# Three tiles of edges from each group's own first edge, in place of four aligned tiles, in the count table of a graph kernel

## The diff under test

DEPTH goes from four tiles to three, and a group starts at an edge that is a multiple of 32, not of 128, so that 384 edges cover it. The two numbers of each edge (code and column), which VectorE read before from two arrays with a column per aligned tile, are packed side by side by ScalarE, stored in DRAM (`pair_tab`), and loaded group by group from a start in a register. The loads of ten blocks are issued in the layer norm block and the others ten blocks ahead. The code shift is done once for the groups of a block. To find the starts, the window block counts which 32-edge parts have ended before each group; `ended` is float16 now and seven small links on one partition are added.

```diff
-DEPTH = 4
-RING = 2 * DEPTH
+DEPTH = 3
+RING = 8
+GRAIN = 32
+EARLY = 10
...
+        def load_pairs(sp, b):
+            if b >= 4:
+                sp.wait_ge(s_cl[b % 4], loaded(b - 4))
+            edges = pair_tab.rearrange("c p j a -> (c p j) a")
+            for k, at in enumerate(edge_starts(sp, FIRST_W[b], BLOCK_W[b])):
+                sp.dma_start(pairs_in[:, FIRST_W[b] + k, :, :].rearrange("p t a -> p (t a)"),
+                             edges[bass.ds(at, DEPTH * P), :].rearrange("(p t) a -> p (t a)", t=DEPTH)
+                             ).then_inc(s_cl[b % 4], 16)
...
-        def shift_codes(dve, first, los):
+        def shift_codes(dve, b):
+            first, many = FIRST_W[b], BLOCK_W[b]
+            dve.wait_ge(s_cl[b % 4], loaded(b))
             dve.wait_ge(built.pair, first * DEPTH + 1)
-            for k, lo in enumerate(los):
-                dve.tensor_scalar(rel[:, k, :], code_t[:, bass.ds(lo, DEPTH)], win_f[:, bass.ds(first + k, 1)], None,
-                                  ALU.subtract).then_inc(s_rel, 1)
+            dve.tensor_tensor(rel[:, 0:many, :], pairs_in[:, first:first + many, :, 0],
+                              win_f[:, first:first + many].unsqueeze(2).to_broadcast([P, many, DEPTH]), ALU.subtract
+                              ).then_inc(s_rel, 1)
+            dve.wait_ge(s_rel, b + 1)
...
-                dve.tensor_scalar(other[:, s, :], iota_c[:, :], col_t[:, bass.ds(lo + j, 1)], None, ALU.is_equal
+                dve.tensor_scalar(other[:, s, :], iota_c[:, :], pairs_in[:, w, j, 1:2], None, ALU.is_equal
                                   ).then_inc(built.pair, 1)
...
+                        sp.wait_ge(s_pa, 2)
+                        sp.dma_start(pair_tab[c0:c1, :, :, :].rearrange("c p j a -> p c (j a)"),
+                                     pack.rearrange("p c j a -> p c (j a)")).then_inc(s_ms, 16)
+                        sp.wait_ge(s_ms, 48)
...
+                        act.copy(pack[:, :, :, 0], cut(codeq)).then_inc(s_pa, 1)
+                        act.wait_ge(s_f, 9)
+                        act.copy(pack[:, :, :, 1], cut(colq)).then_inc(s_pa, 1)
...
-                c.link(dve.tensor_tensor(ended, last.unsqueeze(2).to_broadcast([P, CT, NTW]), starts, ALU.is_lt))
+                for g in range(PARTS_T):
+                    c.link(dve.tensor_tensor(ended[:, g, :, :], ends[:, :, g:g + 1].to_broadcast([P, CT, NTW]), starts,
+                                             ALU.is_lt))
...
+                c.link(dve.tensor_scalar(edge0, PS[0:1, 7, 0:NTW], float(GRAIN), None, ALU.mult))
...
+                c.link(dve.tensor_copy(edge_i[:, :], edge0))
...
-                pe.wait_ge(s_w, 2)
+                for g in range(PARTS_T):
+                    pe.wait_ge(s_w, g + 2)
+                    for c in range(CT):
+                        pe.matmul(PS[0:1, 7, 0:NTW], one_c, ended[:, g, c, :], start=(g == 0 and c == 0),
+                                  stop=(g == PARTS_T - 1 and c == CT - 1))
                 for c in range(CT):
-                    pe.matmul(PS[0:1, 5, 0:NTW], ones[:, 0:1], ended[:, c, :], start=(c == 0), stop=(c == CT - 1))
+                    pe.matmul(PS[0:1, 5, 0:NTW], one_c, ended[:, PARTS_T - 1, c, :], start=(c == 0), stop=(c == CT - 1))
...
+                for b in range(EARLY):
+                    load_pairs(sp, b)
...
+                    if b + EARLY < NBLK:
+                        load_pairs(sp, b + EARLY)
```

More of the change, by code:

```diff
@@ L77 @@
 KB = 5
-WLEN = 9600
+WLEN = 9604
 Build = namedtuple("Build", "free pair evicted")
@@ L145, in gnn_kernel @@
         dst_tab = dram("dst_tab", [CT, P, P], I16)
+        pair_tab = dram("pair_tab", [CT, P, P, 2])
         mask_tab = dram("mask_tab", [CT, P, MW])
@@ L188, in gnn_kernel @@
         rel = sb("rel", [P, 8, DEPTH])
+        edge_i = sb("edge_i", [1, NTW], I32)
         lo_i = sb("lo_i", [1, NTW], I32)
@@ L202, in gnn_kernel, with edge_starts @@
         starts_held = []
-        def tile_starts(dve, first, many):
+        def edge_starts(sp, first, many):
             if not starts_held:
-                starts_held.extend(dve.alloc_register(f"tiles{k}") for k in range(max(BLOCK_W)))
+                starts_held.extend(sp.alloc_register(f"edges{k}") for k in range(max(BLOCK_W)))
             regs = starts_held[0:many]
-            dve.load(regs, lo_i[0:1, bass.ds(first, many)])
-            return [dve.snap(r, min_val=0, max_val=T - DEPTH) for r in regs]
+            sp.load(regs, edge_i[0:1, bass.ds(first, many)])
+            return [sp.snap(r, min_val=0, max_val=T * P - DEPTH * P) for r in regs]
@@ new lines, in loaded @@
+        def loaded(b):
+            return 16 * sum(BLOCK_W[c] for c in range(b % 4, b + 1, 4))
+        def load_pairs(sp, b):
[6 more added lines that the diff above has]
+                             ).then_inc(s_cl[b % 4], 16)
@@ L213, in gnn_kernel @@
         built = Build(*[nc.alloc_semaphore(a) for a in ("pair_free", "pair_ready", "window_evicted")])
         s_rel = nc.alloc_semaphore("codes_shifted")
+        s_cl = [nc.alloc_semaphore(f"pairs_loaded{i}") for i in range(4)]
+        FIRST_W = [sum(BLOCK_W[0:b]) for b in range(NBLK + 1)]
+        pairs_in = work[:, 8192:8192 + NREAL * DEPTH * 2].rearrange("p (w t a) -> p w t a", w=NREAL, t=DEPTH)
         s_stored = [nc.alloc_semaphore(f"window_stored{i}") for i in range(KEPT_W)]
-        def shift_codes(dve, first, los):
+        def shift_codes(dve, b):
+            first, many = FIRST_W[b], BLOCK_W[b]
+            dve.wait_ge(s_cl[b % 4], loaded(b))
@@ L220, in shift_codes @@
             dve.wait_ge(built.pair, first * DEPTH + 1)
-            for k, lo in enumerate(los):
-                dve.tensor_scalar(rel[:, k, :], code_t[:, bass.ds(lo, DEPTH)], win_f[:, bass.ds(first + k, 1)], None,
-                                  ALU.subtract).then_inc(s_rel, 1)
-        def window_dve(dve, w, k, lo):
-            dve.wait_ge(s_rel, w + 1)
+            dve.tensor_tensor(rel[:, 0:many, :], pairs_in[:, first:first + many, :, 0],
+                              win_f[:, first:first + many].unsqueeze(2).to_broadcast([P, many, DEPTH]), ALU.subtract
+                              ).then_inc(s_rel, 1)
@@ L229, in window_dve @@
+            dve.wait_ge(s_rel, b + 1)
+        def window_dve(dve, w, k):
             dve.wait_ge(built.free, w * DEPTH + DEPTH)
@@ L595, in tile_tables @@
             cut_at = (c1 - c0) * P
-            s_f, s_tt, s_te, s_mk, s_ms, s_bb = (sem("rows_made"), sem("rows_turned"), sem("tiles_made"),
-                                                 sem("masks_made"), sem("masks_stored"), sem("base_spread"))
+            s_f, s_tt, s_te, s_mk, s_ms, s_bb, s_pa = (
+                sem("rows_made"), sem("rows_turned"), sem("tiles_made"), sem("masks_made"), sem("masks_stored"),
+                sem("base_spread"), sem("pairs_packed"))
+            pack = work[:, 8192:8192 + nc_ * P * 2].rearrange("p (c j a) -> p c j a", c=nc_, a=2)
             cols = slice(c0, c1)
@@ L682, in _ @@
                                      ).then_inc(s_ms, 16)
-                        sp.wait_ge(s_ms, 32)
+                        sp.wait_ge(s_pa, 2)
+                        sp.dma_start(pair_tab[c0:c1, :, :, :].rearrange("c p j a -> p c (j a)"),
+                                     pack.rearrange("p c j a -> p c (j a)")).then_inc(s_ms, 16)
+                        sp.wait_ge(s_ms, 48)
                         sp.sem_inc(passed, 1)
+                @block.scalar
+                def _(act):
+                    with when(act, flag):
+                        act.wait_ge(s_f, 5)
+                        act.copy(pack[:, :, :, 0], cut(codeq)).then_inc(s_pa, 1)
+                        act.wait_ge(s_f, 9)
+                        act.copy(pack[:, :, :, 1], cut(colq)).then_inc(s_pa, 1)
         tile_tables(0, CR)
@@ L691, in gnn_kernel @@
                                              sem("row_masks"), sem("row_masks_stored"), sem("x_zeroed"))
-        ended, begun = [stg[:, 1792 + i * CT * NTW:1792 + (i + 1) * CT * NTW].rearrange("p (c w) -> p c w", c=CT)
-                        for i in range(2)]
+        begun = stg[:, 1792:1792 + CT * NTW].rearrange("p (c w) -> p c w", c=CT)
+        PARTS_T = P // GRAIN
+        room = hT[:, :, :].rearrange("p k n -> p (k n)")
+        ended = room[:, T:T + PARTS_T * CT * NTW // 2].bitcast(F16).rearrange("p (g c w) -> p g c w", g=PARTS_T, c=CT)
+        ends = room[:, 4400:4400 + PARTS_T * CT].rearrange("p (c g) -> p c g", c=CT)
+        edge0, span_w = room[0:1, 4440:4440 + NTW], room[0:1, 4700:4700 + NTW]
+        one_c = iota_c[:, 1:2]
         hi, lo, many, upto, none, over = [stg[0:1, 5200 + 256 * i:5200 + 256 * i + NTW] for i in range(6)]
@@ L705, in _ @@
                 starts = win_f[:, 0:NTW].unsqueeze(1).to_broadcast([P, CT, NTW])
-                first, last = small[:, 51:51 + CT], small[:, 4:4 + CT]
-                c.link(dve.tensor_scalar(last, key[:, :, P - 1], float(NQ), None, ALU.mult))
```

(27 more changed lines are left out.)

## The program it belongs to

```python
h = jnp.maximum(_layernorm(x), 0.0)
# layer 0: attention, 8 edge types, 4 heads
feat_all = jnp.einsum('ni,rhid->rnhd', inputs, conv_weights)
feat_src_e, feat_dst_e = feat_all[edge_type, edge_src], feat_all[edge_type, edge_dst]
e = jax.nn.leaky_relu(sum(feat_src_e * attn_l) + sum(feat_dst_e * attn_r), 0.2)
alpha = softmax of e over the edges of one target
x = x + segment_sum(alpha[..., None] * feat_src_e, edge_dst) + h_bias
h = jnp.maximum(_layernorm(x), 0.0)
# layer 1: three rounds; here dst = edge_index[0] = src of above, and src = dst of above
h = h @ W_in + b_in
for l in range(3):
    agg = jax.ops.segment_sum(h[src], dst, num_segments=n) / deg
    h = jax.nn.relu(agg @ W_agg[l] + h @ W_self[l] + b_hid[l])
x = x + h @ W_out + b_out
```

## Baseline

| what | value |
|---|---|
| median of 3 runs | 2577.85 us |
| the profiled execution, its own time | 2581.03 us |
| its span | 2579.1 us |
| busy in the span: PE, DVE, ACT, POOL | 2143.6, 1384.5, 717.5, 576.9 us |
| mean granted TensorE clock | 0.89 of full |
| first code shift (L222), last pair comparison begins (L232) | 148.3, 599.3 us |
| last feature matmul begins (L1215) | 601.5 us |
| 300 to 500 us: PE busy, DVE busy, granted clock, DMA share | 196.25, 194.11 us, 1.00, 0.44 |
| SyncE's queue waits for an eviction (L251) before a store of a window (L257) | 363.8 us in 233 waits |
| barriers: window block begins, layer norm block begins (roughly) | 52, 80 us |
| DMA packets, bytes | 249540, 290.31 MB |

### Its profile

How to read it: one execution, slowest core, us unless ns; L and a number is a source line. 1 busy time by engine, 2 the same in 40 slices (tenths; PEclk the granted TensorE clock), 3 DMA queues, 4 the chain that set the end, 5 groups by cost and what they waited for, 6 DMA issues and landing times. The chain is left out here.

```text
span 2579.1 us, 29932 instructions
## 1 busy us (share of the span) xinstructions
PE 2143.6 (83%) x9258; PEld 1166.6 (45%) x9259; DVE 1384.5 (54%) x3828; ACT 717.5 (28%) x2133; POOL 576.9 (22%) x549
## 2 busy tenths in 40 slices
PE   2389999994576777767787649999989999999999
PEld 1243334432454545545555424444454444544445
DVE  5779999993466655655565538888821111101001
ACT  0144445441344454535544421010000000000000
POOL 3200000004476766757676000000000000000000
PEclk7599999997677787877777879999989999999999
DMA  5034444445344544535454233323222222233332
GB/s 148 16 99 150 153 147 156 155 155 176 90 130 123 149 132 122 149 106 158 119 146 118 56 109 92 92 72 92 65 89 82 88 87 82 87 111 103 120 99 81
DMA packets 249540, 290.31 MB, mean 113 GB/s; under 512 B 53330, under 2 KB 212247, under 8 KB 249111
## 3 DMA queue, kind: packets, MB, share of 16 engines
q1 hardware_dynamic: 195278, 181.12, 22.8%
q0 software_dynamic: 24192, 67.12, 10.0%
q10 hardware_dynamic: 29896, 39.99, 4.4%
HBM read 201.20 MB, written 86.96 MB: 112 GB/s over the span
## 5 line engine op out<-in xcount | busy, mean ns | idle before, releaser
L1905 PE MATMUL PS<-a_sb,y_sb 128*128 128x512 f16 (+2 forms) x4320 | 874.8, 363 | 43.7 <-DVE y_sb L1981 31.1
L1070 POOL DMA_INDIRECT work<-feat_tab,fidx_i x504 | 536.2, 1064 | 784.3 <-issue 652.9
L1905 PEld LDWEIGHTS PS<-a_sb,y_sb 128*128 128x128 bf16 (+1 forms) x4320 | 408.1, 98 | 510.2 <-issue 70.1
L1275 PE MATMUL PS<-work,stg 128*128 128x260 f32 x1008 | 329.4, 483 | 3.9 <-ACT work L1130 2.3
L1130 ACT ACTIVATE work<-work 128x64 f32<-128x64 f32 x1344 | 326.7, 332 | 5.9 <-issue 5.6
L233 DVE TENSOR_SCALAR side<-iota_c,col_t 128x512 f16<-128x512 f16 x940 | 324.1, 345 | 0.2
L243 PE MATMUL PS<-side 128*128 128x512 f16 x940 | 253.9, 383 | 20.2 <-DVE side L233 12.1
L1275 PEld LDWEIGHTS PS<-work,stg 128*128 128x128 f32 x1008 | 230.1, 240 | 73.3 <-issue 26.0
L1995 DVE TENSOR_TENSOR mean<-PS,rdeg 128x1024 f32<-128x1024 f32 (+1 forms) x24 | 27.2, 1134 | 416.0 <-PE PS L1905 415.7
L1847 ACT ACTIVATE hT<-mean,bh_c 128x512 f32<-128x512 f32 (+1 forms) x48 | 30.3, 678 | 789.5 <-DVE mean L1999 789.5
L232 DVE TENSOR_SCALAR side<-iota_c,rel 128x128 f16<-128x128 f16 x940 | 231.4, 246 | 0.0
(11 more groups left out here) (243 smaller groups left out, 1670.2 us busy)
## 6 DMA issues: line engine op xcount, KB each, us to landing
a_sb<-a_tab SPq DMA_DIRECT2D x126, 640.0 KB, 4.3
feat_tab<-stg ACTq DMA_DIRECT2D x120, 260.0 KB, 2.1
a_tab<-side SPq DMA_DIRECT2D x235, 128.0 KB, 1.7
stg<-dst_tab SPq DMA_DIRECT2D x42, 384.0 KB
work<-feat_tab,fidx_i POOLq DMA_INDIRECT x504
h_tab<-outs SPq DMA_DIRECT2D x42, 130.0 KB
h_tab<-outs SPq DMA_DIRECT2D x8, 520.0 KB, 3.4
stg<-h_tab SPq DMA_DIRECT2D x8, 520.0 KB
```

The source lines that it names most:

```text
L1070: pool.indirect_dma_start(out=ring[:, s, 0:FE], out_offset=None, in_=feat_tab[:, :], in_offset=bass.IndirectOffsetOnAxis(ap=idx, axis=0)). ...
L1275: mm = pe.matmul(PS[:, OUTS[j], 0:EXT], onehot[:, t, :], ring[:, j * U + t, 0:EXT], start=(t == 0), stop=(t == U - 1), skip_group_check=True)
L1905: mm = pe.matmul(SUMS(ug, n)[:, f, :], y_sb[l % 2][0:rows_of, kb, s, f * P:(f + 1) * P], a_sb[0:rows_of, load % SLOTS, kb % KB, 0:n], star ...
```

## Measured

The edit saved 2.7% of the run time.

The changed kernel takes 2502.91 us, the median of 10 runs (2495.77 to 2513.36), against 2576.99 us for the kernel before in its 10 runs: a ratio of 0.9726, 95% interval 0.9691 to 0.9761. The forecast was 2534 us. Of each kernel one execution was profiled; their spans are 2509.6 and 2579.1 us.

What follows compares the result with a forecast made beforehand. The prediction took TensorE as the bound left after the change: 2577.85 us, less 55 for a fourth of its pair matmuls, plus 11 for edge counting, table store and held-up window stores, made 2534 us, range 2508 to 2564.

Steps and rivals of the forecast that it cites:

- the fourth tile: In the pair and feature stage: dropping a fourth of TensorE's pair matmuls gains 55 us and no more.
- TensorE is the bound after the change: In the pair and feature stage: VectorE, at about 313 us, stops being the limit; TensorE, at 392 us, is left.
- TensorE's need, put at 448 us before and 392 after: Pair and feature stage: pair matmuls at 0.236 us, 940 then 705, plus feature records at 0.47 us each.
- VectorE at 438 us: Stage before the change: 940 pairs at 0.43 us plus 34 us of code shifts, of the stage's 453 us.
- the shifts were counted as work only: VectorE's 235 code shifts in the stage: 34.0 us before; 30 shifts of a block's groups replace them, some 10 us.
- the 9 us ahead of the stage: Before the stage: 7 us for counting 32-edge parts and seven small links, partly under other work; 2 us storing the pair table.
- the early loads: 78 loads ahead of the stage, about 0.4 us of issue each, 31 us, fit before er_tab's first store at 115.75 us.
- loads in the way of window stores: In the stage: tiny packets of later loads, 128 to a load, may hold up window stores now and then, 2 us.
- The strong case against: Loads clog the stores' queue: 2 us at each of 30 blocks, 30 us ahead, 2605 us in all; slower given 0.05.

## Looking back

### Why the prediction was wrong

**The main cause of the measured outcome.** The stage in which pairs and feature products are made went from 453 to 373 us. Before the change VectorE filled it: 940 pairs 0.426 us apart are 400 us, and the starts of blocks, with their register loads and eight small shifts, added 50. TensorE needed 408 us of its own. In a turn of two groups and a feature product the two were level, TensorE with 3.44 us and VectorE with 3.40, and the ring of pairs held just those two groups, so whatever held VectorE up at a block's start could not be made good. The change did two things that both count. It took the fourth tile away from both engines, and it took the register loads and all but one of the shifts out of VectorE's stream. With fixed starts and one shift a block, and four tiles kept, the stage fell by 36 us, to 417. The fourth tile gave the other 45. Put back on top of the changed kernel, where VectorE has slack, the reads made the stage 17.6 us longer. The shares hang on the order; the sum of 81 does not.

**Right: TensorE is the bound after the change.** VectorE waited 50 us for TensorE after it, and the profile shows no such wait before. Before it the two were close, as the prediction had it, but VectorE was the fuller one: making TensorE's fourth matmul of a group narrow gave 5.5 us, leaving VectorE's fourth pair out gave 25.5, and both gave 47.

**Wrong: TensorE's need, put at 448 us before and 392 after.** This is the step that failed. The prediction sized it from eight pair matmuls drawn 1.89 us long, 0.236 each, and four records of a feature product drawn 1.88 us long. Both runs were drawn to the modelled end of their last matmul, which overlaps the start of the next run by 0.17 us. From start to start they took 1.73 us (0.216 a matmul) and 1.71 (0.427 a record). TensorE needed 408 us before and 357 after. The prediction had VectorE at 438 us, and with 448 for TensorE took TensorE as the bound before as well; with 408, VectorE is the bound, and the gain runs from 453 us down to TensorE's 357 and what comes on top, not from 448 down to 392. The inflated 448 agreed with the measured 453, and so hid that 45 us of the stage were TensorE waiting. The Trainium skill's page "TensorE: Matmul & The Clock Gate", section "Step-by-step: what each phase is for", says that the drain of one matmul overlaps the next and gives 215.7 ns as the measured gap at 512 columns; this trace agrees, with 0.216 us. The same page's section "Back-to-back issue gap" also names 131 ns as sustained at 512 columns; no run here came near it.

**Wrong: the shifts were counted as work only.** The prediction gave the 34 us that the shifts are drawn to VectorE, took VectorE out of the bound and so gave nothing for their removal. The same row of the profile shows 20 us of idle time in front of them. From the last comparison of a block to the first of the next it was 1.9 us in the median, against 0.26 elsewhere, 50 us in all, and it fell on a ring without reserve.

**Right in size: the fourth tile.** 55 us were forecast for it, with 0.236 us a matmul; TensorE's need fell by 51 us (235 x 0.216), and 45 were left once late stores had taken 11 back and a few small holds had gone.

**Right in sum by luck: the 9 us ahead of the stage.** Forecast were 7 us for the longer count of edges, 2 for the store of the table and none for the early loads. The layer norm block began 3 us later. The loads did not fit ahead of the stores of er_tab, a table that the same queue writes before the stage: 78 of them took 59 us of SyncE's queue, not 31, and the first of these stores was issued at 144 us in place of 116. With 15 loads ahead in place of 78 the stage began at 150.0 us and not at 157.3.

**Right in kind, too small: loads in the way of window stores.** 2 us were forecast. Seven long turns cost 11 us, and with 63 more of the loads in the stage thirteen cost 18. The strong case against, that the loads clog the queue and cost 2 us at every block and 30 us ahead, did not come: the stalls were rare, and the last store of er_tab was issued 10 us later than before, and 7 us later than with 15 loads ahead. (Its sum was off, too: 2577.85 - 55 + 60 + 30 is 2613, not 2605.)

### What to carry to other kernels

Take an engine's need from start to start of long unbroken runs, never from a run's drawn length, above all when the sum happens to agree with what was measured. Read the idle time in a row of the profile along with its busy time. Where two engines run at one pace with a ring that holds only one turn, a small hold that recurs is paid in full, so look for the turns that take longer than the rest before costing the work itself. Small loads share a queue with stores that free buffers: moving them from one stage to the other (ten blocks ahead or two) only moved the cost here, 7 to 8 us from one side to the other.

### What the runs showed of the hardware that was not expected

- Loads of 128 pieces of 24 bytes with their starts from registers began 0.52 us apart on SyncE's queue within a block's row of eight. In the row of 78 ahead of the stage about 2.4 us passed from the last load of one block to the first of the next, 59 us in all. It was so from the first block on, and the code has a wait for earlier loads only from the fifth; SyncE loads a block's starts into registers there, but whether that is what takes the time was not tried. A load landed 1.7 us after issue in the median.
- A pair matmul cut from 512 to 16 columns was not nearly free. The turn with three full and one narrow matmul in a group took 3.15 us against 3.01 with three, 0.07 us for each narrow one.
- A block's start with register loads in front of the shifts held VectorE back more when it had slack than when it was the bound: for nothing that the profile shows, the shifts behind them waited 9 us in the kernel before, 35 us with VectorE's fourth pair left out, and 32 us on top of the changed kernel, up to 2.4 us at a time. Without register loads the profile shows no such wait (fixed starts, and the changed kernel). Why the wait grows was not tried.
